# A graph layer with token routing on one core: the main part written twice, chosen by a flag, with steps of a pair's finish moved by one to two slots

## The chip, the cores and the metric

One core of one Trainium2 chip runs the kernel. The metric is the device time of one execution in microseconds (us); where several executions were timed, their median. The core's engines are TensorE (PE, with its weight loads as PEld), VectorE (DVE), ScalarE (ACT), GpSimd (POOL) and SyncE (SP), which only issues DMA transfers here.

## The reference

The input is 6250 nodes of 256 features and 206,250 edges (source and destination, sorted by destination, each node with an edge to itself). `_gelu`, `_silu` and the like are defined but not used.

```python
xn = _layernorm(x, axis=-1)
x = x + _L0_gnn_ref(xn, ...) + _L0_mix_ref(xn[None], ...)[0]
x = x + _L0_ffn_ref(_layernorm(x, axis=-1)[None], ...)[0]

def _L0_gnn_ref(x, W, b, src, dst):
    h = x * rsqrt(deg_out)[:, None]
    agg = segment_sum(h[src], dst, num_segments=N)
    h = relu((agg * rsqrt(deg_in)[:, None]) @ W + b)
    return h / maximum(norm(h, axis=1, keepdims=True), EPS)

def _L0_ffn_ref(h, gate_w, gate_b, w1, b1, w2, b2):
    probs = softmax(x @ gate_w + gate_b)
    idx = argmax(probs)                      # one of 8 experts per node, up to C rows each
    buf = zeros((E, C, D)).at[idx, pos].set(x, mode='drop')
    y = relu(buf @ w1 + b1) @ w2 + b2        # times the probability, back to the nodes
```

`_L0_mix_ref` is a linear attention over all nodes, which the kernel has folded into one 256 x 256 matrix by the time that the main part begins.

## The kernel before

The program has three parts. The first (to about 397 us) reads the graph, counts degrees and builds `h_all`, the scaled features of all nodes in fp16 as high and low halves. The last (from about 1252 us) runs the eight experts. Between them lies the **main part**, which the change is about.

The main part goes through the 49 **blocks** of 128 nodes (`NB = 49`). Each node has 64 places for incoming edges (`SLOT = 64`). For a block, DVE writes one-hot marks of its edges' sources in four **chunks** (`chunk`, `marks`, L1648, two operations each: one of 128x2048, one of 128x1568); PE turns them in 16 **slots** of four small matmuls (`build`, L1434) into a matrix of edge counts, ACT copies each slot out of PSUM (`tile_evac`, L1075; four banks in turn, so that PE can be four slots ahead), and in the next block's time PE multiplies that matrix with `h_all` (49 matmuls of 128x512, `sum_up`, L1440, three or four behind each slot but the first).

The keys of block b+1 (which edges it has) come from DVE (`key_halves`, L1778 and L1779) and POOL (`block_keys`, L771 to L778), are transposed by PE (L1379) in block b and copied out by ACT (L999, semaphore `key_out`); DVE's second chunk operation pair of a block waits for `key_out`.

A node with more than 64 edges needs **extra rounds**. `more_at` holds, for each block, how many rounds all blocks before it need; `more` at the end of each block reads two of these numbers into registers on each engine (`more_rounds`, two loads at L468 and L469), compares them (L470) and runs the rounds if there are any. On PE a closing matmul of zeros (L1462) follows, which tells ACT that the block's sum is done.

Blocks go in **pairs** (`NQ = 24` pairs and a last single block). `main_phase` runs three blocks, pair 0, a loop of 21 turns (pairs 1 to 21) and pair 22, then `tail`. A pair's two blocks are written one after the other: `gnn(..., 1, first)` and `gnn(..., 0, second)`. Beside the slots of these blocks the **finish** of an earlier pair is done: `first` (on DVE `route` of the pair before, ending with L2056; on PE `count`, the mix matmuls L1330 and `place` L1536; then on DVE `add_slots` L2023 and the sum and its statistics up to L1987) and `second` (ACT's square root L1149, DVE's normalised rows L1997, PE's transposes L1243, ACT's copy L1152, PE's gate matmuls L1518, DVE's arg-max from L2004 to L2013, ACT's exponential L1156).

The order on each engine is that of the code; a step of the finish has a slot number `s` in PE's and ACT's code and a chunk number `c` in DVE's. Engines wait for each other through semaphores only. A step that waits holds up all that stands behind it on its engine.

Of the kernel before, what the change touches and what calls it, by code (L numbers as in the profile page):

```python
# [24 lines left out]
NB = -(-N // P)  # L25
# [79 lines left out]
def build(nc, x, src, dst, gnn_w, gnn_b, w_qkv, w_out, b_out, gate_w, gate_b, w1, b1, w2, b2, out):  # L105
# [325 lines left out]
    def main_phase(eng, gnn, prepare, first, second, tail):  # L431
        for b in range(3):
            gnn(b, b % 2, lambda place: prepare(b, place))

        def pair(q):
            gnn(q * 2 + 3, 1, lambda place: first(q, place))
            gnn(q * 2 + 4, 0, lambda place: second(q, place))
# [198 lines left out]
    def _(pool):  # L636
# [109 lines left out]
        def more(b):  # L746
# [18 lines left out]
            more_rounds(pool, b, work)  # L765
# [34 lines left out]
        def gnn(b, k, fin):  # L800
# [5 lines left out]
            if not fixed(b, 0):  # L806
                more(b - 1)
# [19 lines left out]
        def tail():  # L827
            first(NQ - 1)
            more(NB - 1)
# [85 lines left out]
    def _(act):  # L915
# [168 lines left out]
        def more(b, k):  # L1084
# [9 lines left out]
            more_rounds(act, b, work)  # L1094

        def gnn(b, k, fin):
# [6 lines left out]
            for s in range(SLOTS):  # L1103
# [3 lines left out]
                if s == 0 and not last_block(b):  # L1107
# [3 lines left out]
            if not fixed(b, 0):  # L1111
                more(b - 1, 1 - k)
# [45 lines left out]
        def tail():  # L1158
            half_out(NB - 2, 1)
            for s in (8, 9, 11):  # L1160
                first(NQ - 1, s)
            second(NQ - 1, 0)
            more(NB - 1, 0)
            half_out(NB - 1, 0)
            second(NQ - 1, 9)
            for s in (8, 9, 11):
                first(NQ, s)
            second(NQ, 0)
            second(NQ - 1, 15)
            second(NQ, 9)  # L1170
# [67 lines left out]
    def _(pe):  # L1238
# [204 lines left out]
        def more(b, k):  # L1443
# [17 lines left out]
            more_rounds(pe, b, work)  # L1461
            t_.matmul(agg_ps[k][:, 0:2], zeros16[:, 0:P], zeros16[:, 0:2], start=False, stop=True).then_inc(agg_done, 1)  # L1462

        def gnn(b, k, fin):
            for s in range(SLOTS):
# [5 lines left out]
                if s == 0 and not last_block(b):  # L1471
# [14 lines left out]
            if not fixed(b, 0):  # L1486
                more(b - 1, 1 - k)

        def first(q, s):
            w, o = blocks_of(q), fin_of(q)  # L1490
            if s == 3 and not first_pair(q):
# [3 lines left out]
            if s == 4:  # L1495
# [6 lines left out]
            if s == 12 and not first_pair(q):  # L1502
                place(q - 1)

        def second(q, s):
# [3 lines left out]
            if s == 8:  # L1509
# [4 lines left out]
            if s == 11:  # L1514
# [24 lines left out]
        def tail():  # L1539
            for s in (3, 4):  # L1540
# [4 lines left out]
            first(NQ - 1, 12)  # L1545
            sum_up(0, range(NB // 2, NB))
            more(NB - 1, 0)
            first(NQ, 4)
            for s in (8, 11):
# [648 lines left out]
```

## Time and profile before

| what | us |
|---|---|
| median of 3 executions | 1594.32 (1591.78 to 1595.45) |
| the profiled execution, its own time | 1590.14 |
| its span, first to last instruction | 1588.7 |
| PE busy | 1412.1 (89% of the span) |
| DVE busy | 1305.8 (82%) |
| ACT busy | 926.8 (58%) |
| POOL busy | 712.9 (45%) |
| mean granted clock of TensorE, in parts of full speed | 0.966 |

The profile is a trace of one execution. It gives each operation's start and length, and for idle time ahead of one what ended it (its releaser), as far as semaphores show it; loads of registers, branches and semaphore steps are not counted as busy. Ends of matmuls are modelled, so that one matmul seems to run on for a little while the next already runs.

### The profile page before, as it was taken

How to read it: one execution, taken by the hardware profiler on the slowest of the kernel's cores; microseconds unless marked ns; L12 is line 12 of the kernel's file. 1: busy time of each engine (PE TensorE's matmuls, PEld its weight loads, DVE VectorE, ACT ScalarE, POOL GpSimd, SP SyncE). 2: the span in 40 equal slices, each digit the busy share in tenths (PEclk: the TensorE clock that was granted, in tenths of full speed). 3: DMA queues.
4: the chain of work that ended last, by engine and by line, in shares of the span. 5: the costliest groups of instructions: out<-in, count | busy, mean ns of one | idle time of the engine just before them, and what ended most of it. 6: DMA issues, size and time to landing. Idle time of an engine off the chain costs nothing. (4 is left out here: it accounts for less than half of the span.)

```text
span 1588.7 us, 39183 instructions
## 1 busy us (share of the span) xinstructions
PE 1412.1 (89%) x11633; PEld 965.1 (61%) x11634; DVE 1305.8 (82%) x2630; ACT 926.8 (58%) x2090; POOL 712.9 (45%) x740
## 2 busy tenths in 40 slices
PE   3999999995899999999999999999999399989985
PEld 3666766664455555555555555555554297879985
DVE  7998999989678888888888888888886478667775
ACT  4465566565556556666565656565655266565743
POOL 3577777215222233332223333223331358676575
PEclk8899999997999999999999999999999599999998
DMA  9011111000011011000001000001011434343220
GB/s 288 28 39 39 37 40 34 26 20 20 3 36 35 33 50 49 33 33 33 33 34 65 33 33 33 33 33 66 33 33 42 136 119 140 95 134 117 74 73 19
DMA packets 61420, 89.53 MB, mean 56 GB/s; under 512 B 10411, under 2 KB 40749, under 8 KB 61312
## 3 DMA queue, kind: packets, MB, share of 16 engines
q1 hardware_dynamic: 49999, 67.18, 12.6%
q0 software_dynamic: 11328, 21.23, 4.6%
q8 instruction: 43, 0.70, 0.2%
q14 instruction: 50, 0.41, 0.1%
HBM read 62.89 MB, written 35.01 MB: 62 GB/s over the span
## 5 line engine op out<-in xcount | busy, mean ns | idle before, releaser
L1440 PE MATMUL bank<-reg_b,reg_a 128*128 128x512 f16 x2401 | 638.4, 380 | 2.5 <-issue 1.4
L1075 ACT ACTIVATE reg_a<-bank 128x392 f16<-128x392 f32 x784 | 368.5, 498 | 235.6 <-PE bank L1434 232.5
L1648 DVE TENSOR_TENSOR reg_c<-iota_v,reg_c 128x2048 f16<-128x2048 f16 (+2 forms) x398 | 424.8, 1089 | 96.0 <-PE bank L1434 92.5
L771 POOL COPY key_deg<-deg_k 128x1 f32 (+1 forms) x49 | 93.7, 1911 | 495.0 <-DVE reg_c L1779 495.0
L1434 PEld LDWEIGHTS bank<-reg_a,reg_c 128*128 128x128 f16 x3136 | 214.1, 99 | 162.5 <-issue 32.7
L1434 PE MATMUL bank<-reg_a,reg_c 128*128 128x98 f16 x3136 | 270.1, 208 | 18.9 <-ACT reg_a L1075 12.2
L1440 PEld LDWEIGHTS bank<-reg_b,reg_a 128*128 128x128 f16 x2401 | 195.1, 97 | 120.3 <-issue 7.0
L1648 DVE TENSOR_TENSOR reg_a<-iota_h,reg_c 128x1568 f16<-128x1568 f16 x196 | 213.5, 1089 | 0.0
L1330 PE MATMUL bank<-reg_w,xnT_t 128*128 128x512 f16 x588 | 137.9, 384 | 6.5 <-issue 3.6
L1605 PE MATMUL bank<-w_hi,hid_hi 128*128 128x256 f32 (+1 forms) x368 | 108.1, 294 | 12.0 <-DVE w_lo L2123 6.8
L1607 PE MATMUL bank<-w_hi,hid_lo 128*128 128x256 f32 (+1 forms) x368 | 105.3, 286 | 0.0
L1606 PE MATMUL bank<-w_lo,hid_hi 128*128 128x256 f32 (+1 forms) x368 | 105.3, 286 | 0.0
L1269 PE MATMUL bank<-reg_c 128*64 128x98 f16 x1616 | 91.6, 213 | 10.0 <-DVE reg_c L1648 7.5
L1330 PEld LDWEIGHTS bank<-reg_w,xnT_t 128*128 128x128 f16 x588 | 54.1, 98 | 70.5 <-issue 7.9
L1588 PE MATMUL bank<-xT_hi,w_hi 128*128 128x512 f32 (+2 forms) x240 | 86.1, 359 | 8.2 <-issue 3.1
L1269 PEld LDWEIGHTS bank<-reg_c 128*64 128x64 f16 x1616 | 80.4, 113 | 20.9 <-DVE reg_c L1648 8.2
L887 POOL DMA_INDIRECT out<-reg_d,give_idx x64 | 74.7, 1167 | 34.6 <-POOL reg_d L896 14.7
L709 POOL DMA_INDIRECT reg_b<-in_dst,row_i x49 | 57.8, 1180 | 60.3 <-PE bank L1269 47.4
L847 POOL DMA_INDIRECT reg_b<-tok_rows,take_idx x64 | 76.0, 1188 | 17.1 <-issue 11.0
L1220 ACT ACTIVATE reg_d<-reg_d,slot_prb 128x256 f32<-128x256 f32 (+1 forms) x46 | 22.6, 506 | 104.5 <-DVE reg_d L2160 99.9
L1589 PE MATMUL bank<-xT_lo,w_hi 128*128 128x512 f32 (+2 forms) x240 | 81.7, 340 | 0.0
L1590 PE MATMUL bank<-xT_hi,w_lo 128*128 128x512 f32 (+2 forms) x240 | 81.5, 339 | 0.0
(343 smaller groups left out, 2661.9 us busy)
## 6 DMA issues: line engine op xcount, KB each, us to landing
reg_b<-in_L_ffn_w SPq DMA_DIRECT2D x16, 1024.0 KB
tok_rows<-reg_e SPq DMA_DIRECT2D x24, 512.0 KB, 3.7
xnT_rows<-xnT_t SPq DMA_DIRECT2D x25, 256.0 KB
x_t<-in_x SPq DMA_DIRECT2D x24, 256.0 KB
xnT_t<-xnT_rows SPq DMA_DIRECT2D x24, 256.0 KB, 2.9
out<-reg_e SPq DMA_DIRECT2D x24, 256.0 KB
reg_a<-in_x SPq DMA_DIRECT2D x1, 3072.0 KB, 25.2
reg_a<-in_x SPq DMA_DIRECT2D x1, 2560.0 KB, 14.4
```

The costliest lines, as they stand in the source:

```text
L771: g.tensor_copy(key_deg[:, :], deg_k[:, ds(b, 1)])
L1075: return a.activation(AT[k].rearrange("p h (w t) -> p h w t", w=2)[:, :, :, s * GROUP:(s + 1) * GROUP], tile_ps[bk][:, 0:GROUP * 2 * NB].r ...
L1269: ins = t_.matmul(hist_ps, oh_lo[k][:, t, :], oh_hi[k][:, t, :], start=False, stop=last and t == HT - 1)
L1330: ins = t_.matmul(out_ps, left[:, lx, m, c * P:(c + 1) * P], right(lw, c), start=(n + c == 0), stop=(n == 2 and c == DC - 1))
L1434: ins = t_.matmul(tile_ps[bk][:, i * 2 * NB:(i + 1) * 2 * NB], lo_ring[c][:, s % CG * GROUP + i, :], hi_ring[c][:, s % CG * GROUP + i, :], ...
L1440: ins = t_.matmul(agg_ps[k][:, :], AT[k][:, h, :], h_all[:, h, :], start=(first and h == 0), stop=False)
L1588: t_.matmul(bank[f % 4][:, 0:w], w1_hi[:, c, fs], xT_hi[:, c, at], start=(c == 0), stop=False)
L1589: t_.matmul(bank[f % 4][:, 0:w], w1_hi[:, c, fs], xT_lo[:, c, at], start=False, stop=False)
L1605: t_.matmul(y_ps, hid_hi[:, f, at], w2_hi[:, f, :], start=(f == 0), stop=False)
L1606: t_.matmul(y_ps, hid_hi[:, f, at], w2_lo[:, f, :], start=False, stop=False)
L1607: ins = t_.matmul(y_ps, hid_lo[:, f, at], w2_hi[:, f, :], start=False, stop=(f == FC - 1))
L1648: return v_.tensor_tensor(out.rearrange("p t (v u) -> p t v u", u=2), iota.rearrange("p (v u) -> p v u", u=2).unsqueeze(1).to_broadcast(sh ...
```

## The change

Every engine's main part behind the third block is written twice. Ahead of it each engine loads `more_at[NB]`, the number of all extra rounds; if it is positive, the copy with `more` in each block runs, else a copy in which no block loads or compares (`rounds_of` and the rounds are left out; the closing matmul L1462 stays). The first three blocks keep the look-up. In `tail`, the two registers of the last block are loaded at its beginning instead of at the place where they are compared. On PE and ACT nine steps get other slot numbers: the keys' transposes and their copy 0 to 2; the count 3 to 5, the mix 4 to 6, `place` 12 to 14; the square root 0 to 3; the transposes 8 to 10 and their copy 9 to 11; the gates 11 to 13. DVE's steps stay where they were.

```diff
--- before.py
+++ after.py
-        pair(0)
-        with eng.Fori(1, NQ - 2) as q:
-            pair(q)
-        pair(NQ - 2)
+        def pairs(with_rounds):
+            def pair(q):
+                gnn(q * 2 + 3, 1, lambda place: first(q, place), with_rounds)
+                gnn(q * 2 + 4, 0, lambda place: second(q, place), with_rounds)
+
+            pair(0)
+            with eng.Fori(1, NQ - 2) as q:
+                pair(q)
+            pair(NQ - 2)
+
+
+        all_rounds = eng.value_load(more_at[0:1, NB:NB + 1], min_val=0, max_val=XMAX)
+        with eng.If(all_rounds > 0):
+            pairs(True)
+        with eng.Else():
+            pairs(False)
         tail()
...
-    def more_rounds(eng, b, work):
-        first = eng.value_load(more_at[0:1, ds(b, 1)], min_val=0, max_val=XMAX)
-        last = eng.value_load(more_at[0:1, ds(b + 1, 1)], min_val=0, max_val=XMAX)
-        with eng.If(first < last):
-            with eng.Fori(first, last) as r:
-                work(r)
+    def rounds_of(eng, b):
+        return [eng.value_load(more_at[0:1, ds(b + n, 1)], min_val=0, max_val=XMAX) for n in range(2)]
+
+    def more_rounds(eng, rounds, work):
+        if rounds:
+            first, last = rounds
+            with eng.If(first < last):
+                with eng.Fori(first, last) as r:
+                    work(r)
...
-                if s == 0 and not last_block(b):
+                if s == 2 and not last_block(b):
                     key_evac(b + 1, 1 - k)
...
-                more(b - 1, 1 - k)
+                more(b - 1, 1 - k, rounds_of(act, b - 1) if with_rounds else None)
...
         def second(q, s):
             w, o = blocks_of(q), fin_of(q)
-            if s == 0:
+            if s == 3:
                 act.wait_ge(fin_var, q + 1)
...
-            if s == 9:
+            if s == 11:
                 act.wait_ge(fin_xn2T, q + 1)
...
         def tail():
+            last_rounds = rounds_of(act, NB - 1)
...
-                if s == 0 and not last_block(b):
+                if s == 2 and not last_block(b):
                     if k == 0:
                         fin(-1)
                     block_keys(b + 1, 1 - k)
...
-            if s == 3 and not first_pair(q):
+            if s == 5 and not first_pair(q):
...
-            if s == 4:
+            if s == 6:
...
-            if s == 12 and not first_pair(q):
+            if s == 14 and not first_pair(q):
                 place(q - 1)
...
-            if s == 8:
+            if s == 10:
                 pe.wait_ge(fin_xn2, q + 1)
...
-            if s == 11:
+            if s == 13:
                 pe.wait_ge(fin_xn2T_out, q + 1)
```

What this moves is shown at three places of the loop. First **DVE between the two blocks of a pair**, from the statistics (BN_AGGR) to the next chunk. Before:

```order
L1987 BN_AGGR reg_e<-reg_e 128x2 x2
L468 ISA
L468 TENSOR_LOAD more_at
L468 ISA x2
L469 ISA
L469 TENSOR_LOAD more_at
L469 ISA x2
L470 COMPARE_AND_BRANCH
L471 UNCONDITIONAL_BRANCH
L471 ISA
```

After, in the copy without rounds:

```order
L2001 BN_AGGR reg_e<-reg_e 128x2 x2
L1923 ISA
L1662 TENSOR_TENSOR reg_c<-iota_v,reg_c 128x2048
L1662 TENSOR_TENSOR reg_a<-iota_h,reg_c 128x1568
L1888 ISA
L1888 SCALAR_TENSOR_TENSOR reg_e<-bank,rin,reg_c 128x256
L2009 RECIPROCAL reg_e<-reg_e 128x2
L1947 REGISTER_ALU
L2011 TENSOR_SCALAR reg_e<-reg_e 128x256 x2
```

The two loads, the compare and the branches with their register steps are gone; one register step and the chunk follow.

Then **PE at the beginning of the second block**: the closing matmul (zeros), builds (98 wide), sums (512 wide), keys (64x64). Before:

```order
L1462 MATMUL bank<-zeros 128x2
L1467 ISA
L1468 ISA
L1434 MATMUL bank<-reg_a,reg_c 128x98 x4
L1384 REGISTER_ALU
L1379 MATMUL bank<-ident,reg_c 64x64 x4
L1468 REGISTER_ALU
L1434 MATMUL bank<-reg_a,reg_c 128x98 x4
L1477 REGISTER_ALU
L1440 MATMUL bank<-reg_b,reg_a 128x512 x3
L1468 REGISTER_ALU
L1434 MATMUL bank<-reg_a,reg_c 128x98 x4
```

After:

```order
L1475 MATMUL bank<-zeros 128x2
L1480 ISA
L1481 ISA
L1447 MATMUL bank<-reg_a,reg_c 128x98 x4
L1481 REGISTER_ALU
L1447 MATMUL bank<-reg_a,reg_c 128x98 x4
L1490 REGISTER_ALU
L1453 MATMUL bank<-reg_b,reg_a 128x512 x3
L1481 REGISTER_ALU
L1447 MATMUL bank<-reg_a,reg_c 128x98 x4
L1397 REGISTER_ALU
L1392 MATMUL bank<-ident,reg_c 64x64 x4
```

The keys' transposes now stand behind the third build and three sums instead of behind the first build.

Last **ACT at the same place**: `half_out` (into reg_c, with rin) is the first row before; 98x4 are the slots' copies, reg_c<-bank the keys' copy, the 128x2 step the square root. Before:

```order
L1082 ACTIVATE reg_c<-bank,rin 128x256
L1104 ISA
L1075 ACTIVATE reg_a<-bank 128x98x4
L998 REGISTER_ALU
L999 ACTIVATE reg_c<-bank 128x256
L1149 ACTIVATE reg_e<-reg_e,eps 128x2
L1104 REGISTER_ALU
L1075 ACTIVATE reg_a<-bank 128x98x4
L1104 REGISTER_ALU
L1075 ACTIVATE reg_a<-bank 128x98x4
```

After (from the first slot's copy on):

```order
L1087 ACTIVATE reg_a<-bank 128x98x4
L1116 REGISTER_ALU
L1087 ACTIVATE reg_a<-bank 128x98x4
L1116 REGISTER_ALU
L1087 ACTIVATE reg_a<-bank 128x98x4
L1010 REGISTER_ALU
L1011 ACTIVATE reg_c<-bank 128x256
L1116 REGISTER_ALU
L1087 ACTIVATE reg_a<-bank 128x98x4
L1161 ACTIVATE reg_e<-reg_e,eps 128x2
```

The keys' copy stands two slots later, and the square root behind the fourth slot's copy instead of behind the keys'.

## Rows read from the trace of the kernel before

**Rows 1.** Windows: stretch, length, busy of PE, PEld, DVE, ACT, POOL, then PEclk, DMA, GB/s.
```profile
463.00:1183.00 720.00, 672.46 (x5650) 393.46 (x5650) 622.92 (x1323) 438.12 (x988) 234.97 (x231) 1.00 0.11 38
```

**Rows 2.** Page, part 5: the group of tile builds over the whole span.
```profile
L1434 PE MATMUL bank<-reg_a,reg_c 128*128 128x98 f16 x3136 | 270.1, 208 | 18.9 <-ACT reg_a L1075 12.2
```

**Rows 3.** Timeline of DVE, one pair: start, length, line, out<-in, count, [idle before].
```profile
601.77 2.14 DVE L1648 TENSOR_TENSOR reg_c<-iota_v,reg_c 128x2048 f16<-128x2048 f16 x1 [1.85 <-PE bank L1434]
...
605.11 1.21 DVE L1648 TENSOR_TENSOR reg_c<-iota_v,reg_c 128x2048 f16<-128x2048 f16 x1
...
621.47 0.25 DVE L1987 BATCH_NORM_AGGREGATE reg_e<-reg_e 128x2 f32<-128x6 f32 x2
623.29 1.23 DVE L1648 TENSOR_TENSOR reg_c<-iota_v,reg_c 128x2048 f16<-128x2048 f16 x1 [1.58 <-PE bank L1434]
...
625.90 0.73 DVE L1997 TENSOR_SCALAR reg_e<-reg_e 128x256 f32<-128x256 f32 x2
...
632.82 0.16 DVE L2004 TENSOR_TENSOR reg_e<-bank,gate_b_bc 128x16 f32<-128x16 f32 x1
...
636.07 2.13 DVE L1648 TENSOR_TENSOR reg_c<-iota_v,reg_c 128x2048 f16<-128x2048 f16 x1 [1.85 <-PE bank L1434]
```

**Rows 4.** Waits of DVE in 600 to 1160: us in total, times, longest.
```profile
DVE reg_c L1648 <- PE bank L1434: 56.5, 33, 1.9
```

**Rows 5.** Timeline of PE, the same pair.
```profile
608.27 1.02 PE L1440 MATMUL bank<-reg_b,reg_a 128*128 128x512 f16 x4
609.13 0.34 PE L1434 MATMUL bank<-reg_a,reg_c 128*128 128x98 f16 x4
...
611.80 1.02 PE L1440 MATMUL bank<-reg_b,reg_a 128*128 128x512 f16 x4
613.53 0.71 PE L1536 MATMUL bank<-reg_w 128*128 128x128 f32 x4 [0.71 <-DVE reg_w L2056]
...
615.74 0.34 PE L1434 MATMUL bank<-reg_a,reg_c 128*128 128x98 f16 x4
...
617.85 0.25 PE L1379 MATMUL bank<-ident,reg_c 128*64 128x64 f16 x4 [0.51 <-DVE inv_acc L2023]
...
622.57 0.34 PE L1434 MATMUL bank<-reg_a,reg_c 128*128 128x98 f16 x4 [0.60 <-ACT reg_a L1075]
...
626.69 0.66 PE L1243 MATMUL bank<-ident,reg_e 128*128 128x128 f32 x4 [0.43 <-DVE reg_e L1997]
...
629.67 0.95 PE L1518 MATMUL bank<-gate_w_sb,reg_e 128*128 128x8 f32 x8
...
634.42 0.35 PE L1434 MATMUL bank<-reg_a,reg_c 128*128 128x98 f16 x4
```

**Rows 6.** Timeline of ACT, the same pair.
```profile
602.13 0.39 ACT L999 ACTIVATE reg_c<-bank 128x256 f16<-128x256 f32 x1
...
621.75 0.30 ACT L1149 ACTIVATE reg_e<-reg_e,eps 128x2 f32<-128x2 f32 x1 [2.82 <-DVE reg_e L1987]
```

**Rows 7.** Timeline of POOL, the same pair.
```profile
634.07 0.32 POOL L778 TENSOR_TENSOR reg_c<-reg_c 128x64 f16<-128x64 f16 x1 [0.18 <-POOL reg_c L775]
635.85 1.27 POOL L814 TENSOR_TENSOR x_t<-x_t,b_out_bc 128x512 f32<-128x512 f32 x1 [1.46 <-issue]
```

**Rows 8.** DMA queues in 600 to 1100: packets, MB, share of 16 engines.
```profile
q1 hardware_dynamic: 13440, 18.35, 10.6%
```

**Rows 9.** Timeline of PE, places that run once: block 1, its end, the loop's entry.
```profile
397.25 0.25 PE L1379 MATMUL bank<-ident,reg_c 128*64 128x64 f16 x4 [1.38 <-POOL reg_c L778]
...
413.14 0.17 PE L1462 MATMUL bank<-zeros 1*128 1x2 f16 x1 [1.68 <-issue]
...
465.12 0.34 PE L1434 MATMUL bank<-reg_a,reg_c 128*128 128x98 f16 x4 [2.02 <-issue]
...
465.95 1.48 PE L1440 MATMUL bank<-reg_b,reg_a 128*128 128x512 f16 x3
```

**Rows 10.** Timeline of PE, the end of the last block.
```profile
1217.77 0.17 PE L1462 MATMUL bank<-zeros 1*128 1x2 f16 x1 [2.16 <-issue]
```

More of the change, by code:

```diff
@@ L433, in main_phase @@
             gnn(b, b % 2, lambda place: prepare(b, place))
-        def pair(q):
-            gnn(q * 2 + 3, 1, lambda place: first(q, place))
-            gnn(q * 2 + 4, 0, lambda place: second(q, place))
-        pair(0)
-        with eng.Fori(1, NQ - 2) as q:
-            pair(q)
-        pair(NQ - 2)
+        def pairs(with_rounds):
[11 more added lines that the diff above has]
+            pairs(False)
         tail()
@@ L744, in _, with more @@
             slots_of(b0)
-        def more(b):
+        def more(b, rounds):
             def work(r):
@@ L798, in _, with gnn @@
         pool.wait_ge(more_out, 1)
[L800 removed]
+        def gnn(b, k, fin, with_rounds=True):
             fin(0)
@@ L806, in gnn @@
             if not fixed(b, 0):
-                more(b - 1)
+                more(b - 1, rounds_of(pool, b - 1) if with_rounds else None)
         def first(q):
@@ L827, in tail @@
         def tail():
+            last_rounds = rounds_of(pool, NB - 1)
             first(NQ - 1)
-            more(NB - 1)
+            more(NB - 1, last_rounds)
             first(NQ)
@@ L1082, in half_out, with more @@
             a.activation(agg_lo[:, k, :], agg_ps[k][:, D:2 * D], ACT.Copy, scale=rin[:, ds(b, 1)]).then_inc(agg_half, 1)
-        def more(b, k):
+        def more(b, k, rounds):
             def work(r):
@@ L1161, in tail @@
                 first(NQ - 1, s)
-            second(NQ - 1, 0)
-            more(NB - 1, 0)
+            second(NQ - 1, 3)
+            more(NB - 1, 0, last_rounds)
             half_out(NB - 1, 0)
-            second(NQ - 1, 9)
+            second(NQ - 1, 11)
             for s in (8, 9, 11):
                 first(NQ, s)
-            second(NQ, 0)
+            second(NQ, 3)
             second(NQ - 1, 15)
-            second(NQ, 9)
+            second(NQ, 11)
             second(NQ, 15)
@@ L1441, in sum_up, with more @@
             return ins
-        def more(b, k):
+        def more(b, k, rounds):
             def work(r):
@@ L1486, in gnn @@
             if not fixed(b, 0):
-                more(b - 1, 1 - k)
+                more(b - 1, 1 - k, rounds_of(pe, b - 1) if with_rounds else None)
         def first(q, s):
             w, o = blocks_of(q), fin_of(q)
-            if s == 3 and not first_pair(q):
+            if s == 5 and not first_pair(q):
                 pe.wait_ge(key_out, min(q * 2 + 5, NB) if isinstance(q, int) else q * 2 + 5)
@@ L1539, in tail @@
         def tail():
-            for s in (3, 4):
+            last_rounds = rounds_of(pe, NB - 1)
+            for s in (5, 6):
                 first(NQ - 1, s)
@@ L1544, in tail @@
             sum_up(0, range(NB // 2), True)
-            first(NQ - 1, 12)
+            first(NQ - 1, 14)
             sum_up(0, range(NB // 2, NB))
-            more(NB - 1, 0)
-            first(NQ, 4)
-            for s in (8, 11):
+            more(NB - 1, 0, last_rounds)
+            first(NQ, 6)
+            for s in (10, 13):
                 second(NQ - 1, s)
-            first(NQ, 3)
-            for s in (8, 11):
+            first(NQ, 5)
+            for s in (10, 13):
                 second(NQ, s)
-            first(NQ, 12)
+            first(NQ, 14)
             count(NQ)
@@ L1875, in agg_evac, with more @@
                                     ALU.mult, ALU.add).then_inc(agg_out, 1)
-        def more(b):
+        def more(b, rounds):
             def work(r):
@@ L1922, in gnn @@
             if not fixed(b, 0):
-                more(b - 1)
+                more(b - 1, rounds_of(dve, b - 1) if with_rounds else None)
         n = [0]
@@ L2060, in tail @@
         def tail():
+            last_rounds = rounds_of(dve, NB - 1)
             agg_evac(NB - 2, 1)
@@ L2064, in tail @@
             second(NQ - 1, 0)
-            more(NB - 1)
+            more(NB - 1, last_rounds)
             agg_evac(NB - 1, 0)
```

14 lines of the change are left out of this document (7 added, 7 removed).

## The prediction

> **What bounds the kernel now.** I read the busy shares by stage first, then the timelines of DVE and PE over one pair of the loop, then ACT and POOL at the places where those two wait. The loop of 21 turns is 720.0 us of the span, and in it PE is busy 672.5 and DVE 622.9 us [rows 1]: neither is full, and both are near it. One pair lasts 636.07 - 601.77 = 34.30 us on DVE [rows 3], and 720.0 / 21 = 34.29 agrees.
>
> On DVE, the reader is to see that a pair has only two idle stretches of any length: 1.58 us between the two blocks and 1.85 us at the loop's turn, both ahead of a chunk [rows 3]. Both stand at the end of a block, 33 times in 560 us with 56.5 us in total [rows 4], 1.7 us each. The trace names a build on PE as releaser. That can't be it: the chunk at 623.29 waits for the last build of the block before, and that one started at 615.74 and was over by 616.1 [rows 5], long before DVE was through with its statistics at 621.72 [rows 3]. What stands between those statistics and the chunk in DVE's order is the look-up: two loads, a compare, a branch. So DVE never waits for another engine in a pair. It works for 34.30 - 1.58 - 1.85 = 30.87 us and looks up for 3.43 us. POOL shows the same look-up as 1.46 us of "issue" [rows 7].
>
> PE, by contrast, waits four times in a pair for others: 0.71 us at `place` for DVE's L2056, 0.51 at the keys for `add_slots`, 0.60 at a build for ACT, 0.43 at the transposes for DVE's normalised rows [rows 5]. ACT is late at that build because its square root stands at slot 0 and waits 2.82 us for the statistics [rows 6]. So DVE sets the period and PE waits for it: each of the four waits ends with something that DVE did last.
>
> **What the change does to a pair.** *The look-up goes* from DVE's path: 2 per pair, 3.43 us. Not all of it can go: the loop's own turn stays. The look-up with a turn is 1.85, without it 1.58, so I leave 0.27 us for the turn. DVE alone would then need 30.87 + 0.27 = 31.14. Its cover, the 1.46 us that POOL spends on its own look-up, goes as well: POOL's addition L814 then starts about 1.5 us earlier, and still meets DVE's first chunk operation. That operation is 2.14 us long beside L814 and 1.23 us without it [rows 3], so the meeting costs 0.91 now, and at most the 1.27 that L814 lasts [rows 7]. I take 0.2 more (bounds 0 and 0.36). DVE: **31.3 us** a pair.
>
> *PE's moved steps.* What does PE need without waits? Behind a slot of four sums the next build starts 609.13 - 608.27 = 0.86 us later; at `place` it took 613.53 - 611.80 = 1.73, so that the stall is 0.87 where the trace counts 0.71 of idle [rows 5] (the modelled ends hide 0.16). With 0.16 for each of the four, the stalls are 0.71 + 0.51 + 0.60 + 0.43 + 4 x 0.16 = 2.89, and PE alone needs 34.30 - 2.89 = **31.4 us**. The look-up itself costs PE almost nothing in the loop, because it lies under the sums that PE still has queued. So with the look-up gone and no step moved, PE would still be held: a step that waits for DVE at slot s keeps PE within that distance of DVE. The moves give PE two slots more, 2 x 0.83 = 1.7 us, at each of the four places, against stalls of 0.6 to 0.9. That is enough for all four at once, since they are all shifted by two: PE simply runs up to two slots further ahead of DVE.
>
> *What is late next.* Steps in the other direction now have less room. The gate matmuls start at 629.67 and last 0.95, and DVE takes them at 632.82 [rows 3, 5], 2.2 us later; the transposes that begin that chain keep their distance to DVE's normalised rows (they wait for them in both versions), and from there the gates are three slots off as before, so the 2.2 stay. The keys' copy ends at 602.52 [rows 6] and DVE's second chunk of that block starts at 605.11 [rows 3]: 2.6 us of room, less the 1.85 us by which DVE comes earlier, is 0.75, if PE's two slots ahead pay for the two slots later. POOL's keys are ready at 634.07 + 0.32 = 634.39 [rows 7], 0.03 before PE's block begins at 634.42 [rows 5]; two slots more make room there too. ACT's square root at slot 3 has four slots of copies behind it before PE runs out of banks.
>
> Both engines need almost the same, 31.3 and 31.4, and must exchange results in both directions, so I take the larger: **31.4 us a pair**, 2.9 less than now. The loop: 21 x 2.9 = -60.9 us. Bounds: 30.87 (nothing left at the turn) gives -72; 32.3 (the keys' room is missed by 0.9, rival 1) gives -42.
>
> **Outside the loop.** Pair 0 has nothing to gain: its PE runs without waits. The last block ends with a look-up that PE can't hide, 2.16 us of issue [rows 10]; it goes, -2.0 (bounds 0 and -2.2; the two loads at the tail's beginning lie under the sums before it). In block 1 the keys hold PE for 1.38 us [rows 9]; two slots of sums now come ahead, -1.0 (0 to -1.4). New is one load, one compare and a jump over the unused copy, on every engine at the same time. The nearest row is the entry of the loop, code that is run for the first time: 2.02 us of issue on PE, and behind it matmuls at about half the pace, three of them 1.48 us long where four take 1.02 otherwise [rows 5, 9]. Another first-time place is 1.68 [rows 9]. I take +2.7 (bounds 0, if it falls under the stall that block 2's end has anyway, and 4). Sum: -60.9 - 2.0 - 1.0 + 2.7 = **-61.2 us**. The profiled execution took 1590.14, so it would be 1528.9. The median of the runs is 4.2 us above it; from 1594.32 the same sum gives **1533 us**, which I forecast.
>
> **Rivals.**
> 1. *A new wait takes the place of the old* (chance 0.20). PE doesn't get ahead by the full two slots, and the keys, which now come two slots later, hold DVE's second chunk: room 2.6 - 1.85 - 1.7 = -0.9 us, so that a pair takes 32.3 us: -42 in the loop, 1552 us. For it: `key_out` is on both engines' way in each block, and ACT has the exponential ahead of it. Against: PE has every reason to run ahead, since nothing else holds it.
> 2. *Only part of DVE's two stretches is the look-up* (0.06). POOL's whole look-up with the loop's turn is 1.46 us [rows 7], 0.39 less than DVE's 1.85; if the rest is DVE's own and stays, 2 x 0.4 = 0.8 us a pair are left, DVE needs 32.1, and the time is 1548 us. The Trainium skill has a price for a register load from memory ("DMA: Bandwidth & Descriptors", section "Latency and other measured facts"): a floor of about 600 ns, by which two loads would come to an estimated 1.2 us per block, 2.4 per pair, and the loop to some 20 us less gain than forecast. Against it: POOL is idle when its look-up begins and DVE's sequencer still has address steps ahead of the loads, so the two need not last the same.
> 3. *The look-up stays in place* (0.02): the flag is positive and the first copy runs. Then DVE stays at 34.30, the moves give nothing, and the jump costs 2.7: 1597 us. Against it: 3136 builds [rows 2] are 49 x 64, none of them for an extra round.
> 4. *Slower: each turn of the second copy's loop pays for its code* (0.03). The price is what the first entry shows: 2.02 us of issue and 2 slots at half the pace, 2 x 0.67 more (1.48 against the 0.81 that three matmuls take when four take 1.02), together 3.4 us per turn. It decides from 2.9 us per turn, where it eats the whole gain; at 3.4 the loop is 10.5 us longer than now, and with the 0.3 of the places outside that is 1604 us. Against it: from 600 to 1100 us all packets are those of one queue, q1 [rows 8], none for instructions, so a loop that is longer than the new one runs without any fetch. The Trainium skill ("Runtime: NRT & Kernel Launch", section "Instruction fetch mechanics") says that a taken branch to code outside the two blocks held must fetch it first; by that rule the jump over the unused copy is paid once, and this loop's turns would be paid 21 times if its body outgrew what is held, which the row on the queues speaks against.
> 5. *Better* (0.05): neither the turn nor L814 costs DVE anything, and PE's own need is a little under 31.4, since some of the stall counted above ends late: 30.9 a pair, 1522 us.
>
> **How the numbers follow.** The forecast (31.0 to 31.9 a pair, 1525 to 1544 us) has 0.64. With rivals 1, 2 and 5 it makes faster: 0.95. A measurement of this kernel can tell about 0.2% (3 us) from no change; within that I put 0.01, slower 0.04 (rivals 3 and 4, with little left for the unforeseen). The range runs from 1519, where the loop gives 72 and the entry costs nothing, to 1556, where rival 1 meets an entry of 4 us.
>
> **What would show it.** In the profile after: DVE's chunk behind the statistics follows them by less than 0.2 us; the idle ahead of PE's `place`, keys, transposes and of the build behind the square root is gone or below 0.2 each; a pair lasts 31.0 to 31.9; no instruction packets in the loop; one stall of 2 to 4 us behind block 2. Wrong would be a DVE wait for `key_out` or for the gates in each pair (rival 1), a loop turn with over 1 us of issue (rival 4), an idle of 0.4 us or more left at the blocks' ends (rival 2), or an unchanged one (rival 3). The last part of the program should only start earlier.

## The result, and the profile after

The changed kernel took 1524.07 us (median of 8 executions, 1518.80 to 1528.35), the kernel before in the same comparison 1591.54: a ratio of 0.9577, 95% interval 0.9556 to 0.9599, or 67.5 us less. The forecast was 1533 us with a range of 1519 to 1556. The profiled execution took 1518.71 us.

The page of the changed kernel: span, busy times, and the two queues that carry instructions.

```profile
span 1517.5 us, 37659 instructions
...
PE 1392.3 (92%) x11633; PEld 970.1 (64%) x11634; DVE 1301.5 (86%) x2630; ACT 927.5 (61%) x2090; POOL 713.9 (47%) x740
...
q8 instruction: 38, 0.62, 0.2%
q14 instruction: 52, 0.43, 0.1%
```

The loop of the changed kernel by the windows view (its length, then the busy us of PE, PEld, DVE, ACT and POOL, the granted clock, the DMA share, GB/s):

```profile
462.00:1114.00 652.00, 652.00 (x5650) 395.75 (x5649) 620.34 (x1320) 437.79 (x988) 233.48 (x229) 1.00 0.12 42
```

The waits of the changed kernel from 600 to 1060 us, the two rows of DVE's chunk (total, times, longest):

```profile
DVE reg_c L1662 <- PE bank L1447: 2.8, 8, 0.3
...
DVE reg_c L1662 <- issue: 2.4, 7, 0.3
```

The 21 turns last 652.0 us where they lasted 720.0 [rows 1]; PE is busy in all of it, and the list of waits has no row of PE any more. Of DVE's idle time ahead of chunks, 56.5 us in 560 [rows 4], 5.2 us in 460 are left. Line numbers have moved: L1662 is the chunk (L1648 before), L1447 the build (L1434), L1475 the closing matmul (L1462), L1392 the keys' transposes, L1549 `place`, L1256 the transposes, L1531 the gates.

DVE's timeline over one pair of the changed kernel (start, length, operation, in brackets the idle time ahead):

```profile
617.47 2.18 DVE L1662 TENSOR_TENSOR reg_c<-iota_v,reg_c 128x2048 f16<-128x2048 f16 x1 [0.35 <-issue]
...
637.14 0.25 DVE L2001 BATCH_NORM_AGGREGATE reg_e<-reg_e 128x2 f32<-128x6 f32 x2 [0.15 <-DVE reg_e L1997]
637.30 1.21 DVE L1662 TENSOR_TENSOR reg_c<-iota_v,reg_c 128x2048 f16<-128x2048 f16 x1
...
639.90 0.74 DVE L2011 TENSOR_SCALAR reg_e<-reg_e 128x256 f32<-128x256 f32 x2
...
646.82 0.16 DVE L2018 TENSOR_TENSOR reg_e<-bank,gate_b_bc 128x16 f32<-128x16 f32 x1
...
648.58 2.18 DVE L1662 TENSOR_TENSOR reg_c<-iota_v,reg_c 128x2048 f16<-128x2048 f16 x1 [0.35 <-issue]
```

A pair is 648.58 - 617.47 = 31.11 us. The 1.58 us behind the statistics [rows 3] are gone: the chunk starts at 637.30, 0.16 us behind the start of the last of them. The 1.85 us at the turn are 0.35. The first chunk operation is 2.18 us long, as it was 2.14.

PE's timeline in the same pair:

```profile
617.38 0.17 PE L1475 MATMUL bank<-zeros 1*128 1x2 f16 x1
617.48 0.54 PE L1447 MATMUL bank<-reg_a,reg_c 128*128 128x98 f16 x8
617.86 0.81 PE L1453 MATMUL bank<-reg_b,reg_a 128*128 128x512 f16 x3
...
618.77 0.25 PE L1392 MATMUL bank<-ident,reg_c 128*64 128x64 f16 x4
...
631.63 0.61 PE L1549 MATMUL bank<-reg_w 128*128 128x128 f32 x4
...
642.51 0.60 PE L1256 MATMUL bank<-ident,reg_e 128*128 128x128 f32 x4
...
645.65 0.95 PE L1531 MATMUL bank<-gate_w_sb,reg_e 128*128 128x8 f32 x8
...
648.42 0.17 PE L1475 MATMUL bank<-zeros 1*128 1x2 f16 x1
```

No row has idle time. `place`, keys and transposes start without the 0.71, 0.51 and 0.43 us of [rows 5]. PE's own pair is 648.42 - 617.38 = 31.04 us.

PE's timeline from block 1 to the loop's first turn:

```profile
408.48 0.17 PE L1475 MATMUL bank<-zeros 1*128 1x2 f16 x1 [1.31 <-issue]
...
424.59 0.17 PE L1475 MATMUL bank<-zeros 1*128 1x2 f16 x1 [1.98 <-issue]
...
429.77 0.81 PE L1447 MATMUL bank<-reg_a,reg_c 128*128 128x98 f16 x8 [5.01 <-issue]
...
446.94 0.17 PE L1475 MATMUL bank<-zeros 1*128 1x2 f16 x1
...
462.14 0.17 PE L1475 MATMUL bank<-zeros 1*128 1x2 f16 x1
```

The new cost stands at 429.77: 5.01 us without work between the third block and the copy. The 2.02 us at the first turn of the loop [rows 9] have gone: 462.14 is the last closing ahead of the loop, and PE goes on from there without a stall.

**Where the time went.** From the first closing matmul to the last, the main part takes 1159.0 - 408.5 = 750.5 us where it took 1231.1 - 413.1 = 818.0: 67.5 less. Its parts: the loop 652.0 for 720.1 (-68.1), the last pair and the tail 44.9 for 48.1 (-3.2), block 2 to pair 0 53.7 for 49.8 (+3.9). The profiled executions differ by 71.4; the rest lies mainly ahead of the first closing matmul, which stands anywhere from 408 to 427 us in the kernels of this study. So the experiments below are compared by this length too, from ends rounded to 0.1 us, which leaves that part out.

### The profile page after: what moved, and what is told of

Read it like the earlier page. It is cut to its first block and busy times, and to the rows that moved or that the text cites. A ratio compares the mean times of both kernels' runs of the same rounds, so it can differ in the third digit from the quotient of the medians.

```text
span 1517.5 us, 37659 instructions
## 1 busy us (share of the span) xinstructions
PE 1392.3 (92%) x11633; PEld 970.1 (64%) x11634; DVE 1301.5 (86%) x2630; ACT 927.5 (61%) x2090; POOL 713.9 (47%) x740
## 5 line engine op out<-in xcount | busy, mean ns | idle before, releaser
L1662 DVE TENSOR_TENSOR reg_c<-iota_v,reg_c 128x2048 f16<-128x2048 f16 (+2 forms) x398 | 424.2, 1088 | 28.1 <-PE bank L1447 20.5
L1447 PEld LDWEIGHTS bank<-reg_a,reg_c 128*128 128x128 f16 x3136 | 213.9, 99 | 145.6 <-issue 12.1
L1447 PE MATMUL bank<-reg_a,reg_c 128*128 128x98 f16 x3136 | 262.0, 208 | 10.2 <-issue 5.0
L1662 DVE TENSOR_TENSOR reg_a<-iota_h,reg_c 128x1568 f16<-128x1568 f16 x196 | 214.7, 1095 | 0.0
L1343 PEld LDWEIGHTS bank<-reg_w,xnT_t 128*128 128x128 f16 x588 | 53.7, 98 | 64.5 <-DVE xnT_t L1734 2.6
```

Source lines behind the costliest of these rows:

```text
L1343: ins = t_.matmul(out_ps, left[:, lx, m, c * P:(c + 1) * P], right(lw, c), start=(n + c == 0), stop=(n == 2 and c == DC - 1))
L1447: ins = t_.matmul(tile_ps[bk][:, i * 2 * NB:(i + 1) * 2 * NB], lo_ring[c][:, s % CG * GROUP + i, :], hi_ring[c][:, s % CG * GROUP + i, :], ...
L1662: return v_.tensor_tensor(out.rearrange("p t (v u) -> p t v u", u=2), iota.rearrange("p (v u) -> p v u", u=2).unsqueeze(1).to_broadcast(sh ...
```

## The experiments

| kernel | ratio to before, 95% interval | first to last closing, us | pair, us |
|---|---|---|---|
| before | 1 | 818.0 | 34.3 |
| changed | 0.9577 (0.9556 to 0.9599) | 750.5 | 31.05 |
| e1 moves only | 1.0012 (0.9992 to 1.0032) | 818.1 | 34.3 |
| e2 copies only | 0.9604 (0.9564 to 0.9645) | 752.7 | 31.13 |
| e3 only DVE free | 0.9644 (0.9605 to 0.9683) | 762.9 | 31.37 |
| e4 only DVE looks up | 0.9810 (0.9781 to 0.9839) | 795.7 | 33.33 |
| e5 no flag | 0.9524 (0.9486 to 0.9563) | 744.2 | 31.05 |
| e6 only POOL looks up | 0.9513 (0.9476 to 0.9550) | 745.2 | 31.04 |
| e7 DVE's loads only | 0.9781 (0.9738 to 0.9824) | 784.5 | 33.00 |
| e8 flag early | 0.9487 (0.9450 to 0.9524) | 741.3 | 31.04 |
| e9 DVE's loads early | 0.9707 (0.9679 to 0.9735) | 770.0 | 31.75 |
| e10 copies swapped | 0.9573 (0.9551 to 0.9596) | 751.4 | 31.05 |
| e11 DVE's and PE's early | 0.9595 (0.9559 to 0.9631) | 760.8 | 31.75 |

**e1 and e2: which half of the change does it?** e1 is the kernel before with the nine slot numbers alone, e2 the changed kernel with the old ones. Two of the nine:

```diff
-            if s == 12 and not first_pair(q):
+            if s == 14 and not first_pair(q):
                 place(q - 1)
...
-            if s == 0:
+            if s == 3:
                 act.wait_ge(fin_var, q + 1)
```

> The kernel before with only the nine slot numbers on PE and ACT changed; each block still looks up its rounds on every engine. Theory (DVE's look-up sets the pair of 34.3 us, PE's waits only follow it): DVE's two idle stretches at the ends of blocks stay at 1.6 and 1.85 us, a pair stays at 34.1 to 34.4 us, and the time is 1584 to 1594 us, -0.5% to +0.2%; PE's waits move elsewhere but sum to the same 3 us. Rival (PE's steps stand too early, PE's stalls make the pair long, and the idle ahead of DVE's chunk is a wait for PE as the trace names it): a pair of 31 to 32 us, 1525 to 1545 us.

> The changed kernel with the nine slot numbers of before: two copies, no look-up in the one that runs, no step moved. Theory: DVE is then the longer of the two with 31.3 us a pair, PE's waits shrink by what DVE comes earlier, and what the old places still hold is a part of the gain only: 31.3 to 32.2 us a pair, 1527 to 1548 us. Rival 1 (the moves carry half of the gain or more, since a step that waits at its old slot holds PE as it did before): 32.7 us a pair or more, 1558 us or more. Rival 2 (the moves carry all): 34.3 us a pair, 1590 us.

The moves alone change nothing (818.1 against 818.0 us). DVE's chunks in e1 stand as before:

```profile
630.82 1.23 DVE L1648 TENSOR_TENSOR reg_c<-iota_v,reg_c 128x2048 f16<-128x2048 f16 x1 [1.58 <-PE bank L1434]
...
643.61 2.13 DVE L1648 TENSOR_TENSOR reg_c<-iota_v,reg_c 128x2048 f16<-128x2048 f16 x1 [1.84 <-PE bank L1434]
```

The copies alone give 65.3 of the 67.5 us. In e2 the list of waits has no row of PE in the loop, although each step stands at its old slot; what is left is 0.08 us a pair, at the build behind the square root (0.94 us behind four sums, 0.86 elsewhere). DVE's only idle of note is the turn:

```profile
628.98 2.18 DVE L1662 TENSOR_TENSOR reg_c<-iota_v,reg_c 128x2048 f16<-128x2048 f16 x1 [0.35 <-PE bank L1447]
...
660.13 2.18 DVE L1662 TENSOR_TENSOR reg_c<-iota_v,reg_c 128x2048 f16<-128x2048 f16 x1 [0.35 <-PE bank L1447]
```

So the moves are worth 752.7 - 750.5 = 2.2 us, of which 21 x 0.08 = 1.7 in the loop, and only once the look-up is gone. Both rivals of e2 fall; the pair of 31.13 is also below the 31.3 that its theory had as the least, so that DVE was priced too high. The idle ahead of DVE's chunk was the look-up, not a wait for PE.

**e3 and e4: whose look-up?** One copy, no flag, the steps at their new slots; `looks` is false for DVE alone in e3 and true for DVE alone in e4.

```diff
+        pairs(looks)
-        with eng.If(all_rounds > 0):
-            pairs(True)
-        with eng.Else():
-            pairs(False)
```

> The changed kernel without the flag and with one copy, in which DVE alone has no look-up; POOL, ACT and PE look up in each block as before, and the steps stand where the change put them. (DVE leaves the extra rounds out; these inputs need none.) Theory: only DVE's look-up was on the path: 31.0 to 31.5 us a pair; without the 5.0 us that PE stands at the entry of the copy, and with the last block's look-up, 1515 to 1531 us. Rival (PE has no room left now, so that its own look-up shows, 0.6 us or more a block): 32.2 us a pair or more, 1541 us or more.

> The reverse: one copy, no flag, the steps where the change put them; POOL, ACT and PE have no look-up, DVE alone keeps it. (The other three leave the extra rounds out; these inputs need none.) Theory: DVE's look-up alone holds the pair: 34.0 to 34.4 us a pair, of which 3.2 to 3.5 are DVE's two idle stretches; 1582 to 1592 us. Rival (look-ups of several engines disturb each other, four at a time at one memory, and one alone is short): DVE's stretches fall under 1.2 us each, a pair to 33.2 us or less, 1565 us or less.

Neither came out as the theory had it. In e3 the time, 0.9644 of the kernel before, is above the 1515 to 1531 us expected. The pair is 31.37 us, inside the 31.0 to 31.5, but 0.32 more than without any look-up, and the main part is 12.4 us longer than the changed kernel's, without the entry that the latter pays. PE at the turn of the loop in e3:

```profile
604.89 0.17 PE L1471 MATMUL bank<-zeros 1*128 1x2 f16 x1
605.05 0.59 PE L1443 MATMUL bank<-reg_a,reg_c 128*128 128x98 f16 x8
605.69 0.81 PE L1449 MATMUL bank<-reg_b,reg_a 128*128 128x512 f16 x3
```

From the closing matmul to the next sums it takes 0.80 us, where the changed kernel takes 617.86 - 617.38 = 0.48. PE's look-up costs it 0.32 us per turn, 7 us in the loop; in e11 below, with PE's loads earlier, the turn takes 0.48 again, though there PE also waits for DVE elsewhere. In the kernel before it hardly cost anything: there the same stretch, with the keys in it, takes 0.82 us, and 0.77 in e2, which has the same order and no look-up. Whether it shows in e3 because DVE no longer holds PE or because the steps stand two slots later, no run tells. The rest of e3's length stands at places that run once: the first turn of the loop is 4.4 us longer than the later ones, and the last pair and the tail are 7.2 us longer than in the changed kernel, with 2.82 us of issue ahead of the last block's closing.

In e4 DVE's stretches are whole, so look-ups don't disturb each other. Still the pair is 0.97 us shorter than before. DVE's two chunks behind a look-up in e4:

```profile
624.73 1.23 DVE L1658 TENSOR_TENSOR reg_c<-iota_v,reg_c 128x2048 f16<-128x2048 f16 x1 [1.57 <-PE bank L1443]
...
637.52 1.22 DVE L1658 TENSOR_TENSOR reg_c<-iota_v,reg_c 128x2048 f16<-128x2048 f16 x1 [1.85 <-PE bank L1443]
```

And POOL's addition ahead of the second of them:

```profile
635.86 1.27 POOL L821 TENSOR_TENSOR x_t<-x_t,b_out_bc 128x512 f32<-128x512 f32 x1
```

POOL's addition is over at 637.13, ahead of the chunk, which takes 1.22 us and not 2.13 [rows 3]. In the kernel before POOL's own look-up made the addition late enough to fall on that chunk [rows 7]. So of the kernel before, POOL's look-up too was on the path, by the 0.91 us of this meeting. (In e4 ACT and PE have no look-up either; e5 and e6 below differ in POOL's alone, and by it the same operation takes 2.21 us in e5 and 1.23 in e6.) In the changed kernel both engines come earlier, and they meet again (2.18 us).

**e5: the price of the entry.** The choice is replaced by `pairs(False)`.

> The changed kernel without flag and jump: only the copy without look-up stands behind the third block. (It leaves the extra rounds of the pairs out; these inputs need none.) Measured beside the time by the length of the main part from the first closing matmul to the last, 750.5 us in the changed kernel. Theory (the 5.0 us that PE stands behind the third block are all the price of the entry): that stall goes, the rest stays, 745.5 us, and the ratio to the kernel before falls from 0.958 to about 0.955. Rival (a stall of 2.0 us for the first turn of the loop, which the kernel before has and the changed one has not, comes back, so that the jump costs 3 us net): 747.5 us, ratio 0.956.

744.2 us, 6.3 less than the changed kernel. All of it lies between the first closing and the third: 32.1 us for 38.5. The loop's first turn has no stall here either, so the rival falls. The price is more than the stall of 5.0 us: behind it the changed kernel's first eight builds take 0.81 us, where eight take 0.54 in the loop. The windows of the changed kernel show why (the third number from the end is the granted clock):

```profile
430.00:432.00 2.00, 2.00 (x15) 1.13 (x12) 0.00 (x0) 0.89 (x2) 1.27 (x1) 0.50 0.03 8
432.00:434.00 2.00, 2.00 (x15) 0.99 (x13) 0.00 (x0) 0.77 (x2) 0.00 (x0) 0.50 0.00 0
```

After 5.0 us without work PE gets the lower of its two clock levels (1.2 in place of 2.4 GHz) for some 4 us; in e5 the clock is 1.00 at this place. From its first to its fifth group of builds PE takes 4.97 us (429.77 to 434.74), in e5 3.04 us (433.69 to 436.73). Stall and clock come to 5.0 + 1.9 us; the block ahead of them was 0.6 us shorter than in e5. The half pace behind the loop's entry in the kernel before [rows 9] is the same: 2.02 us of issue, then a granted clock of 0.59 and 0.56 from 465 to 469 us.

**e6: is PE's own need the next bound?** As e5, but POOL keeps its look-up, so that its addition comes after the chunk's start.

> As the kernel without flag, but POOL keeps its look-up (the other three leave the extra rounds out; these inputs need none). In this way POOL's addition comes behind the start of DVE's first chunk operation again later by 1.5 us, and where DVE alone kept its look-up that meeting of the two was gone (the operation took 1.23 us, not 2.14) and the pair 0.97 us shorter. Theory (PE by itself needs 31.0 us a pair): DVE's operation falls from 2.18 to 1.23 us, DVE gets 0.9 us of waits in its place, PE has none, the pair stays at 31.0 us. Rival (DVE still sets the pair of 31.1 us, PE only follows it): 30.2 us a pair, 18 us less than the kernel without flag.

DVE's chunks of one pair in e6:

```profile
623.81 1.23 DVE L1658 TENSOR_TENSOR reg_c<-iota_v,reg_c 128x2048 f16<-128x2048 f16 x1 [0.32 <-issue]
...
627.02 2.35 DVE L1658 TENSOR_TENSOR reg_c<-iota_v,reg_c 128x2048 f16<-128x2048 f16 x1 [0.71 <-ACT reg_c L1007]
...
654.85 1.23 DVE L1658 TENSOR_TENSOR reg_c<-iota_v,reg_c 128x2048 f16<-128x2048 f16 x1 [0.32 <-issue]
```

As the theory had it: the chunk takes 1.23 us, DVE then waits 0.71 us for ACT's copy of the keys, PE waits for nothing, and the pair stays at 654.85 - 623.81 = 31.04 us. PE sets it, and `key_out` is the wait by which it holds DVE.

**e7: which part of the look-up?** As e4, with DVE's two loads but neither compare nor branch.

```diff
-                more(b - 1, rounds_of(dve, b - 1) if with_rounds else None)
+                more(b - 1, (rounds_of(dve, b - 1), None)[1] if with_rounds else None)
```

> One copy, no flag, POOL, ACT and PE without look-up; DVE does the two loads at each block's end and neither the compare nor the branch (so all leave the extra rounds out; these inputs need none). Where DVE had the whole look-up alone, its two stretches were 1.57 and 1.85 us, the pair 33.33 us. Theory (the loads are the most of it): the stretches are 1.2 to 1.5 and 1.5 to 1.8 us, the pair 32.6 to 33.2 us. Rival (the branch is the most of it): under 0.7 us each, the pair 31.0 to 31.6 us.

DVE's chunks behind the loads in e7:

```profile
620.24 1.22 DVE L1658 TENSOR_TENSOR reg_c<-iota_v,reg_c 128x2048 f16<-128x2048 f16 x1 [1.44 <-PE bank L1443]
...
632.84 1.23 DVE L1658 TENSOR_TENSOR reg_c<-iota_v,reg_c 128x2048 f16<-128x2048 f16 x1 [1.67 <-PE bank L1443]
```

1.44 and 1.67 us are left of 1.57 and 1.85. The loads are the most of it: 1.44 / 2 = 0.72 us each between the blocks, (1.67 - 0.33) / 2 = 0.67 at the turn (0.33 is the turn without them). Compare and branch are the other 0.13 and 0.18.

**e9 and e11: the loads beside work, one copy.** In e9 DVE's loads stand behind its third pair of chunk operations; in e11 PE's also stand early, behind slot 11.

```diff
+                if c == 2 and not fixed(b, 0):
+                    rounds = rounds_of(dve, b - 1)
...
-                more(b - 1, rounds_of(dve, b - 1) if with_rounds else None)
+                more(b - 1, rounds)
```

> One copy, no flag, every engine looks up in each block, steps where the change put them. Only DVE's two loads stand elsewhere: behind the third pair of chunk operations of the block (2.2 us of DVE's own work without a wait between) instead of at its end; compare and branch stay at the end. Theory (the loads cost DVE only because each step ahead of them waits for the one before, so that nothing runs while the register is fetched): beside the chunk operations they are hidden, the stretches at the ends fall to 0.6 us or less, DVE needs less than PE, and PE with its look-up sets the pair, 31.4 us as where DVE alone was free of the look-up; 1538 to 1552 us where the kernel before takes 1600. Rival (a load costs its 0.7 us wherever it stands, since the engine's instructions go in order): 1.4 us of idle behind that chunk in each block, 32.6 to 33.3 us a pair, 1566 us or more.

> As the kernel with DVE's two loads early (one copy, no flag, every engine looks up, 770.0 us from the first closing matmul to the last and 31.75 us a pair), and PE's two loads early as well: behind the sums of slot 11 instead of at the block's end. Theory (at the turn of the loop PE's own look-up is what holds the pair: 0.40 us of issue ahead of the first build and a first build that takes 0.27 us longer than without a look-up): both go but for compare and branch, 31.1 to 31.3 us a pair, 755 to 762 us. Rival (what holds PE there is the branch over the rounds' code, or DVE's chunk, which comes 0.52 us late at the same place): 31.6 us a pair or more, 767 us or more.

DVE over one pair in e9:

```profile
626.61 2.06 DVE L1658 TENSOR_TENSOR reg_a<-iota_h,reg_c 128x1568 f16<-128x1568 f16 x1
...
645.35 0.25 DVE L1999 BATCH_NORM_AGGREGATE reg_e<-reg_e 128x2 f32<-128x6 f32 x2 [0.15 <-DVE reg_e L1995]
645.75 1.23 DVE L1658 TENSOR_TENSOR reg_c<-iota_v,reg_c 128x2048 f16<-128x2048 f16 x1
...
657.21 1.23 DVE L1658 TENSOR_TENSOR reg_c<-iota_v,reg_c 128x2048 f16<-128x2048 f16 x1 [0.52 <-PE bank L1443]
```

Beside chunk operations the loads are hidden: nothing is left between the blocks, 0.52 us at the turn. The pair is 31.75 us and not 31.4, since DVE is still the longer one: compare and branch put 0.24 us more between the blocks (645.35 to 645.75; 637.14 to 637.30 in the changed kernel) and 0.17 at the turn, and POOL's addition now falls on the second operation of the chunk, which takes 2.06 us for 0.96. In e11 the theory fell: PE's 0.40 us at the turn went, but in the loop it then waits 0.4 us per turn for DVE, and the pair stays at 31.75: DVE holds it, as in the second half of the rival. Its 9 us against e9 lie at places that run once: 2.4 ahead of the loop, 3.9 in the loop's first turn, 2.7 behind the loop. So its 760.8 us are in the expected 755 to 762 by luck. With one copy of the code, e11's ratio is level with the changed kernel's within the intervals, though its main part is 10.3 us longer in the profiled execution.

**e8 and e10: where the jump stands.** In e8 the choice comes ahead of block 1, with blocks 1 and 2 in both copies. In e10 the copy without look-up stands first.

```diff
-        with eng.If(all_rounds > 0):
-            pairs(True)
+        with eng.If(all_rounds < 1):
+            pairs(False)
         with eng.Else():
-            pairs(False)
+            pairs(True)
```

> The changed kernel with the choice made one step ahead of the second block, so that blocks 1 and 2 stand in both copies too. If the entry has the same price there (5.0 us of PE), what goes is the look-up at the ends of blocks 1 and 2, which PE shows as stalls of 1.31 and 1.98 us: -3.3 us against the changed kernel, ratio to before 0.956. Rival (PE has no queued work at that place and the engines' first steps there wait for each other, so that the entry costs more, or those two stalls are code that runs for the first time and stay): 0 to +3 us, ratio 0.958 to 0.960.

> The changed kernel with the two copies exchanged: the copy without look-up stands first, right behind the third block, and the jump over the unused copy comes at its end, ahead of the tail. Measured from the first build of the main part to the last closing matmul: 781.5 us in the changed kernel, 775.6 without flag. Theory (the 5.0 us at the entry are the jump to code that is far away): PE's stall at the entry falls to 2.5 us or less, and a stall of 2 to 5 us appears between the last pair and the tail: 777 to 782 us, the same time within the measurement. Rival (the 5.0 us are the load, the compare and the branch themselves): the stall at the entry stays 4.5 us or more, and the jump at the end adds 2 us or more: 783 us or more.

PE in e10 at the entry and at the way out of the copy, ahead of the tail:

```profile
432.36 0.52 PE L1447 MATMUL bank<-reg_a,reg_c 128*128 128x98 f16 x8 [0.78 <-issue]
...
1150.07 0.17 PE L1539 MATMUL bank<-reg_e,utri 128*128 128x8 f16 x1 [2.80 <-issue]
...
1152.27 2.10 PE L1343 MATMUL bank<-mix_hl,xnT_t 128*128 128x256 f16 x9 [1.26 <-issue]
```

The stall has moved as the theory said: 0.78 us at the entry, 2.80 and 1.26 at the way out. The total from the first build, 784.6 us, is over the 777 to 782 expected and in the rival's range, though the rival's 4.5 us at the entry are not there; from the first closing on it is 751.4 against 750.5, so the excess lies in block 1, where PE waits 2.81 us for POOL's keys in this run. The block behind the entry is 4.6 us shorter than in the changed kernel and the tail 5.2 us longer: it is the jump over the unused copy that costs 5 us, wherever it stands. That agrees with the Trainium skill ("Runtime: NRT & Kernel Launch", section "Instruction fetch mechanics"): a taken branch to code not held has to fetch it first. The changed kernel's trace shows it as 5.01 us of issue, once. In these 5 us (424.6 to 429.8) the two instruction queues move 4 packets, and 2 in as long a stretch at e10's entry (431 to 436); at the ways out it is 6 in e10 (1147 to 1154) and 1 in the changed kernel (1145 to 1152). Behind e10's way out the granted clock is 0.50 from 1150 to 1156 us, so that there too the slower clock is part of the price.

e8 went further than its theory: from the first build to the last closing 773.6 us against 781.6 of the changed kernel and 775.6 of e5, in which blocks 1 and 2 still look up. There PE waits 4.24 us for DVE's chunk at the beginning of block 1, and the way from the first build to the first closing is 1.2 us longer than in the changed kernel (32.3 for 31.0), so most of the entry's price falls on time in which PE had little to do. It beats both kernels: 0.9487, with an interval that lies below the changed kernel's.

## Why the prediction was right, and where it was not

- *DVE sets the pair, and the look-up is its idle time.* Right: e1 against e2, and the stretches in e4. The releaser that the trace names there was indeed not one.
- *3.43 us of look-up less 0.27 for the turn.* Measured: nothing left between the blocks, 0.35 at the turn.
- *POOL's addition costs DVE 0.2 more.* Measured 0.04 (2.18 for 2.14). The row was read rightly, but what it said of the kernel before was not drawn out: e4 shows that the meeting itself, 0.9 us a pair, hung on POOL's look-up.
- *PE alone needs 31.4 us.* This term of the sum was mis-sized, and it is the main one: PE needs 31.04. The step that failed is the sizing of PE's stalls, "With 0.16 for each of the four". e2 runs the same matmuls in the same order without them, so the two kernels can be set side by side, here at `place` and at the keys. Before (behind the four sums at 611.80 [rows 5]):

```profile
614.08 0.34 PE L1434 MATMUL bank<-reg_a,reg_c 128*128 128x98 f16 x4
...
616.88 0.17 PE L1462 MATMUL bank<-zeros 1*128 1x2 f16 x1
...
618.46 0.81 PE L1440 MATMUL bank<-reg_b,reg_a 128*128 128x512 f16 x3
```

In e2:

```profile
641.48 1.02 PE L1453 MATMUL bank<-reg_b,reg_a 128*128 128x512 f16 x4
...
642.79 0.34 PE L1447 MATMUL bank<-reg_a,reg_c 128*128 128x98 f16 x4
...
645.59 0.17 PE L1475 MATMUL bank<-zeros 1*128 1x2 f16 x1
...
646.35 0.81 PE L1453 MATMUL bank<-reg_b,reg_a 128*128 128x512 f16 x3
```

From the sums to the build behind `place` it is 614.08 - 611.80 = 2.28 us before and 1.31 in e2: the stall cost 0.97, not 0.87. From the closing matmul to the next sums it is 1.58 and 0.76: 0.82, not 0.67. The transposes cost 0.64, not 0.59, the build 0.77 for 0.76. Together 3.20 and not 2.89, and PE's look-up at the turn adds 0.05: 34.30 - 3.25 = 31.05. This is the 7.2 us by which the loop gained more than the -60.9 forecast. "The look-up itself costs PE almost nothing in the loop" held for the kernel before; that e3's 31.37 comes near the 31.4 worked out is chance.

- *With the look-up gone and no step moved, PE would still be held.* Wrong but for 0.08 us a pair (e2). The four stalls of 0.4 to 0.7 us were what PE had to wait for a slower DVE. With the two nearly equal, PE arrives late enough at its old slots too. The moves give 2.2 us.
- *The gates' 2.2 us of room stay.* Wrong. The gates end at 645.65 + 0.95 = 646.60, and DVE takes them at 646.82: 0.2 us. DVE's rows are ready at 639.90 + 0.74 = 640.64, the transposes start at 642.51; they wait for nothing there, so the distance is no longer fixed from that side. It cost nothing, since DVE still finds them done.
- *The keys' room of 0.75 us suffices.* It does, without a wait. Rival 1 had the right mechanism for the next step: in e6, where DVE needs 0.9 us less, the keys hold it for 0.71.
- *The entry costs 2.7 us, at most 4.* Wrong: 6.3 (e5). The nearest row, the entry of the loop [rows 9], was no measure for it: that stall itself was gone when the copy had no branches ahead of the loop. By luck only part of the miss shows. In the profiled execution of the kernel before, the granted clock was 0.66 from 413 to 418 and from 431 to 436 us, behind 1.68 and 2.02 us of issue at the blocks' ends; in e5 it was 1.00 behind both. So block 2 to pair 0 take 47.3 us in e5 where the kernel before took 49.8, and 2.5 of the 6.3 us are hidden.
- *Last block -2.0, block 1 -1.0.* The last pair and the tail gave 3.2. In block 1 PE's wait for keys varies with the run: 1.38 us before and 2.98 in e2, without the moves; with them none at that place in the changed kernel, e5 and e11, but 2.81 in e1, e3 and e10 and 2.65 in e9. What the moves did there can't be told. (Block 1 lies ahead of the first closing, so that this term is no part of the 67.5 above.)
- *Rival 2, only part of the stretches is look-up:* it didn't come. The Trainium skill's floor of about 600 ns for a register load ("DMA: Bandwidth & Descriptors", section "Latency and other measured facts") is a floor: e7 shows 0.67 to 0.72 us per load. *Rival 4:* no turn pays for its code; the two instruction queues carry 1 packet each between 480 and 1090 us:

```profile
q1 hardware_dynamic: 19200, 26.22, 12.3%
q8 instruction: 1, 0.02, 0.0%
q14 instruction: 1, 0.01, 0.0%
```

*Rival 5, better:* half of it came. PE's own need was under 31.4; but the turn costs DVE 0.35 and L814 0.04, so that the pair is 31.05 and not 30.9, at the lower edge of the forecast's 31.0 to 31.9. The 1524 us fall between this rival's 1522 and the forecast's 1525 to 1544.

From the first closing to the last the forecast comes to -60.9 - 2.0 + 2.7 = -60.2 us, and -67.5 were measured: the loop gave 7.2 more and the last pair with the tail 1.2 more, and what stands ahead of the loop cost 3.9 in place of 2.7. With the -1.0 for block 1 the whole sum, -61.2, is 6.3 short of the 67.5 by which the medians differ. The other 2.8 of the 9 us between 1533 and 1524 are the kernel before, which took 1594.32 in the median that the forecast started from and 1591.54 beside the changed one.

## What to carry to other kernels

An idle stretch whose releaser had long been done can be the engine's own look-up: price it from that row, on every engine that does it, also on the one that seems to hide it. Before moving steps to loosen waits, ask whether the waiting engine is only following a slower one; here those waits went almost by themselves. A stall can cost more than the idle time that its row shows, as the same work without it (e2) tells. And where a choice can be made once, put the jump where the bounding engine has little to do anyway, or load the registers beside long operations and keep one copy.

## What the runs showed that was not expected

A look-up on one engine can cost another: POOL's look-up of 1.46 us [rows 7] shifted an addition of 1.27 us onto DVE's chunk, which took 2.14 us for 1.22. Loads behind an operation that nothing follows with a wait are hidden (e9), while the same loads at the end of a chain of waiting steps cost 0.7 us each (e7). And a jump over unused code cost PE 5 us, more than twice the 2.02 us of a loop's first turn, and another 1.9 us at half the clock behind it.
